# The routing phase of a fused attention and mixture-of-experts kernel: the exponential of the gate moved from ScalarE to GpSimd, and the head of each step put ahead of its front

## The chip, the cores and the metric

The kernel runs on one core of a Trainium2 chip. Its time is the device time of one execution in microseconds (us): before the change the median of three runs is 2028.47 us (2026.20 to 2030.62). A core has five engines that run their own instruction streams and meet only through semaphores: TensorE (PE, with its weight loads as PEld), VectorE (DVE), ScalarE (ACT), GpSimd (POOL) and SyncE (SP). Each engine executes its own stream in order, so an instruction that waits holds back all that stands behind it on that engine.

## The reference, cut to what matters

The model is a chain of four layers on 4096 tokens of width 128 (64 batches of 64). Layers 0 to 2 and the attention of layer 3 aren't touched. The last part of layer 3 is a mixture of eight experts, of which each token takes its two best:

```python
def _fuse_moe(x, ln_g, ln_b, rw, rb, fc1_w, fc1_b, fc2_w, fc2_b):
    h = _ln(x, ln_g, ln_b)
    logits = h @ rw.T + rb
    vals, idx = jax.lax.top_k(logits, K)          # K = 2 of E = 8
    gates = jax.nn.softmax(vals, axis=-1)
    ...
    mixed = (gathered * gates_f[..., None]).sum(axis=1).reshape(x.shape)
    return x + mixed
```

With two values the softmax is one exponential: with gap = second − first, the second gate is exp(gap) / (1 + exp(gap)) and the first 1 / (1 + exp(gap)).

## The kernel before, in words

The program runs in eight phases (PHASES, L1808): L0, feed-forward, attention, feed-forward, L2, attention, then ROUTE and MOE. All engines meet at a barrier after each (`meet`, L260). The change is in ROUTE alone, functions `route_pool`, `route_tensor`, `route_vector` and `route_scalar`. ROUTE prepares, for every token and each of its two experts, a row of 130 numbers (128 values, the token's number, the gate) and scatters it to the list of its expert in DRAM (`expert_rows`). MOE then loads those lists, expert by expert.

ROUTE goes over 8 quads, each of four tiles of 128 tokens. `walk` (L85) writes the steps out: two opening steps, a loop of three turns with two steps each, two closing steps. A step n has two parts, both of which occur in all but the outer steps. Its **head** works on quad n + 2:

- DVE normalises the quad's four tiles from X into the row buffer `rows_out[u]` (L1598, four instructions).
- PE transposes them into PSUM (L1526), ACT applies gain and bias into `h_T` (L1641) and copies the normalised rows for the second expert (L1645).
- POOL writes the token numbers into the rows (L1491).

Its **front** works on quad m = n + 1:

- PE multiplies `h_T` with the router's weights (L1506, four products).
- DVE adds the bias (L1545), takes the top values (L1550), the gap (L1553) and the indices (L1555, L1558). ACT takes exp(gap) (L1637). DVE goes on with the denominator (L1560), the hits (L1563), the gates (L1567, L1572) and the counts. PE forms the prefix sums that number the rows (L1513 to L1519), and DVE turns them into the row numbers `slots` (L1581 to L1591).
- POOL scatters the quad's rows by those numbers: eight indirect DMAs, one per tile and expert (L1485 in the trace, L1484 to L1487 in the text), on the semaphore `rows_scattered{v}`.

There are only two row buffers, u = n mod 2 for the head and v = 1 − u for the front. Quads n and n + 2 share buffer u. So the head for n + 2 may write only when the scatters of quad n have landed: on DVE (L1594), on ACT (L1644) and on POOL (L1490) the head waits for `rows_scattered{u}` to reach 128·(k + 1). That count holds all scatters of buffer u up to quad n = 2k + u, and these are issued in the front of step n − 1, one step earlier.

Before the change each engine but ACT runs the front of its step first and the head after it. ACT has the exponential first, then the head.

Of the kernel before, what the change touches and what calls it, by code (L numbers as in the profile page):

```python
# [29 lines left out]
U32 = mybir.dt.uint32  # L30
# [4 lines left out]
P = 128  # L35
S = 64
D = 128
# [111 lines left out]
def build(nc, a, out):  # L149
# [7 lines left out]
    with ctx:  # L157
# [1276 lines left out]
        top = carve((QT, NE))  # L1434
        gap = carve((QT,))
        gap_exp = carve((QT,))
        gap_den = carve((QT,))
        top_at_f = carve((2, QT))
        hit = carve((2, QT, NE))
# [30 lines left out]
            return len(ROUTING) * (quads - 1) + ROUTING.index(name) + 1  # L1470

        def route_pool(e, c):
            e.wait_ge(sem("rows_blank"), 16 * (NT + NTOK // BLANKS))

            def step(k, u, head, front, back):
                n = 2 * k + u
                m, v = n + 1, 1 - u
                if front:
                    wait_alone(e, sem("rows_numbered"), m + 1)
                    wait_alone(e, sem("rows_doubled"), m + 1)  # L1480
                    wait_alone(e, sem("routing"), routed("gate1", m + 1))
                    wait_alone(e, sem("routing"), routed("slots", m + 1))
                    for i in range(2):
                        for t in range(QT):  # L1484
                            e.indirect_dma_start(  # L1485
                                out=expert_rows, out_offset=bass.IndirectOffsetOnAxis(ap=slots[:, v, i, t:t + 1], axis=0),
                                in_=rows_out[:, v, i, t], in_offset=None).then_inc(sem(f"rows_scattered{v}"), 16)  # L1487
                if head:
                    if not opening(k):
                        wait_alone(e, sem(f"rows_scattered{u}"), 128 * (k + 1))  # L1490
                    e.tensor_copy(rows_out[:, u, :, :, D].bitcast(U32),  # L1491
                                  ids[:, 0:2 * NT].rearrange("p (i t) -> p i t", i=2)[:, :, bass.ds(QT * (n + 2), QT)])\
                        .then_inc(sem("rows_numbered"), 1)
            walk(e, NQ, step)
            for u in range(2):
                e.wait_ge(sem(f"rows_scattered{u}"), 128 * NQ // 2)

        def route_tensor(e, c):
            def step(k, u, head, front, back):
                n = 2 * k + u  # L1500
                m, v = n + 1, 1 - u
                if front:
                    e.wait_ge(sem("moe_hT_kept"), m + 1)
                    wait(e, sem("routing"), routed("logits", m))
                    for t in range(QT):
                        ins = e.matmul(PS[:, 1, NE * t:NE * t + NE], h_T[:, v, P * t:P * t + P], w_router[:, :],  # L1506
                                       start=True, stop=True)
                    ins.then_inc(sem("moe_logits_done"), 1)
                    e.wait_ge(sem("routing"), routed("both", m + 1))
                    wait(e, sem("routing"), routed("carry", m))  # L1510
                    wait(e, sem("routing"), routed("place", m))
                    o = PS[:, 2, 0:QT * NE]
                    e.matmul(o, before_tok[:, :], both[:, v].rearrange("p t x -> p (t x)"), start=True, stop=False,  # L1513
                             skip_group_check=True)
                    for t in range(QT - 1):
                        e.matmul(o[:, NE * (t + 1):].rearrange("p (t x) -> p t x", x=NE), all_ones,
                                 both[:, v, t].unsqueeze(1).to_broadcast([P, QT - 1 - t, NE]), start=False, stop=False,
                                 skip_group_check=True)
                    e.matmul(o.rearrange("p (t x) -> p t x", x=NE), all_ones,  # L1519
                             carry[:, v].unsqueeze(1).to_broadcast([P, QT, NE]), start=False, stop=True,  # L1520
                             skip_group_check=True).then_inc(sem("moe_prefix_done"), 1)
                if head:
                    e.wait_ge(sem("moe_normed"), n + 3)
                    wait(e, sem("moe_hT_kept"), n + 2)
                    for t in range(QT):
                        ins = e.transpose(PS[:, 0, P * t:P * t + P], rows_out[:, u, 0, t, 0:D], ident[:, :])  # L1526
                    ins.then_inc(sem("moe_transposed"), 1)
            e.wait_ge(sem("moe_ones"), 1)
            walk(e, NQ, step)
            e.wait_ge(sem("routing"), routed("carry", NQ))  # L1530
            e.matmul(PS[:, 3, 0:NE], all_ones, carry[:, NQ % 2], start=True, stop=True).then_inc(sem("moe_counted"), 1)

        def route_vector(e, c):
# [6 lines left out]
            def step(k, u, head, front, back):  # L1540
                n = 2 * k + u
                m, v = n + 1, 1 - u
                if front:
                    e.wait_ge(sem("moe_logits_done"), m + 1)
                    e.tensor_tensor(logits, PS[:, 1, 0:QT * NE].rearrange("p (t x) -> p t x", t=QT),  # L1545
# [43 lines left out]
                    e.tensor_reduce(slots_f, picked, AX.X, ALU.add).then_inc(sem("routing"), 1)  # L1589
                    e.wait_ge(sem("routing"), routed("slots_f", m + 1))  # L1590
                    e.tensor_copy(slots[:, v], slots_f).then_inc(sem("routing"), 1)  # L1591
                if head:
                    if not opening(k):
                        wait_alone(e, sem(f"rows_scattered{u}"), 128 * (k + 1))  # L1594
                        wait_alone(e, sem("moe_transposed"), n + 1)
                    for t in range(QT):
                        at = bass.ds(QT * (n + 2) + t, 1)
                        ins = e.tensor_scalar(rows_out[:, u, 0, t, 0:D], X[:, at].rearrange("p a d -> p (a d)"),  # L1598
                                              tile_mean[:, at], tile_inv_std[:, at], ALU.subtract, ALU.mult)
                    ins.then_inc(sem("moe_normed"), 1)  # L1600
            walk(e, NQ, step)

            made = [0]
# [27 lines left out]
        def route_scalar(e, c):  # L1631
            def step(k, u, head, front, back):
                m = 2 * k + u + 2
                if front:
                    e.wait_ge(sem("routing"), routed("gap", m))
                    wait(e, sem("routing"), routed("gate1", m - 1))
                    e.activation(gap_exp, gap, ACT.Exp).then_inc(sem("moe_gap_exp"), 1)  # L1637
                if head:
                    e.wait_ge(sem("moe_transposed"), m + 1)
                    wait(e, sem("moe_logits_done"), m - 1)  # L1640
                    e.activation(h_T[:, u], PS[:, 0], ACT.Identity, bias=col("moe_b"), scale=col("moe_g"))\  # L1641
                        .then_inc(sem("moe_hT_kept"), 1)
                    if not opening(k):
                        wait_alone(e, sem(f"rows_scattered{u}"), 128 * (k + 1))  # L1644
                    e.activation(rows_out[:, u, 1, :, 0:D], rows_out[:, u, 0, :, 0:D], ACT.Copy)\  # L1645
                        .then_inc(sem("rows_doubled"), 1)
# [298 lines left out]
```

## Time and profile before

| | before |
|---|---|
| time, median of 3 runs | 2028.47 us |
| the profiled execution: its time | 2030.62 us |
| the profiled execution: its span | 2029.1 us |
| busy: PE, DVE, ACT, POOL | 82%, 68%, 56%, 47% of the span |
| ROUTE, from its first instruction to the start of its last scatter | 1700.83 us to 1803.37 us |
| POOL's first scatter of quad 0, of quad 7 | 1712.77 us, 1794.50 us |

The span is the stretch from the first instruction to the last of the profiled execution, and its own time is 1.5 us more. A timeline row gives an instruction's start and length in microseconds. In brackets stands how long the engine had been idle before it and what ended that, where it was idle. "issue" there is idle time for which the profile shows no wait. The shares of busy time are averages over eight phases with different limits, so that for this change only the stretch of ROUTE says anything.

### The profile page before, as it was taken

What the parts mean: (1) busy time and instruction counts of PE and PEld (TensorE: products, weight loads), DVE (VectorE), ACT (ScalarE), POOL (GpSimd) and SP (SyncE); (2) the same over time, 40 slices, a digit from 0 to 9 for tenths busy, and PEclk for the clock granted to TensorE, in tenths of its full rate; (3) what the DMA queues carried; (4) which work ended last, traced back from release to release, by engine and by line L of the source; (5) the groups of instructions that cost most, each with busy time, mean ns of one, the idle gap of its engine ahead of it and who ended that gap; (6) DMA issues with size and microseconds to landing.
All of it is one profiled execution on the core that took longest, in us unless ns stands there. A gap on an engine that the chain in (4) does not pass through costs nothing. (4 is left out here: it accounts for less than half of the span.)

```text
span 2029.1 us, 56439 instructions
## 1 busy us (share of the span) xinstructions
PE 1658.9 (82%) x17626; PEld 1291.2 (64%) x17626; DVE 1376.8 (68%) x4296; ACT 1144.0 (56%) x3299; POOL 959.4 (47%) x1434
## 2 busy tenths in 40 slices
PE   5899999999996879998888765369998885439882
PEld 5788888888884756666666652146666664337771
DVE  2677777777776568787777547867787774328773
ACT  1577777777773345666665322247777773117771
POOL 1434444443433434556666423434444443646773
PEclk9999999999998989999999785779999996559996
DMA  6766666666660032220000000000000000126665
GB/s 184 147 152 151 151 145 143 157 144 150 151 149 25 0 133 96 94 81 16 16 16 13 1 0 1 0 4 0 0 6 11 12 12 11 46 96 199 211 209 157
DMA packets 214507, 166.84 MB, mean 82 GB/s; under 512 B 27344, under 2 KB 188496, under 8 KB 214160
## 3 DMA queue, kind: packets, MB, share of 16 engines
q1 hardware_dynamic: 205840, 142.85, 28.3%
q0 software_dynamic: 8576, 22.88, 3.3%
q8 instruction: 45, 0.74, 0.2%
q14 instruction: 46, 0.38, 0.1%
HBM read 91.92 MB, written 73.76 MB: 82 GB/s over the span
## 5 line engine op out<-in xcount | busy, mean ns | idle before, releaser
L842 POOL TENSOR_TENSOR sb_work<-sb_work,sb_cols 128x512 f32<-128x512 f32 x128 | 134.4, 1050 | 299.2 <-ACT sb_work L1056 191.0
L701 ACT ACTIVATE sb_probs<-sb_probs,sb_work 128x128 f32<-128x128 f32 x512 | 198.7, 407 | 114.4 <-DVE sb_work L626 114.4
L983 DVE TENSOR_REDUCE sb_work<-PS 128x8 f32<-128x512 f32 x256 | 175.1, 684 | 53.1 <-PE PS L883 53.0
L280 POOL TENSOR_SCALAR sb_next_var_eps<-sb_next_moments 128x1 f32<-128x1 f32 (+1 forms) x184 | 43.4, 236 | 321.5 <-DVE sb_next_moments L275 321.3
L1021 ACT ACTIVATE sb_work<-sb_work 128x512 f32<-128x512 f32 x256 | 161.2, 630 | 56.0 <-DVE sb_work L985 55.8
L861 PE MATMUL PS<-sb_ident,sb_work 128*128 128x128 f32 x1024 | 165.2, 285 | 33.6 <-ACT sb_work L1021 28.2
L985 DVE TENSOR_TENSOR sb_work<-PS,sb_work 128x512 f32<-128x512 f32 x256 | 176.9, 691 | 8.8
L861 PEld LDWEIGHTS PS<-sb_ident,sb_work 128*128 128x128 f32 x1024 | 114.7, 143 | 68.5 <-ACT sb_work L1021 55.2
L906 PE MATMUL PS<-sb_v_ones,sb_work 128*64 128x18 f32 x4096 | 144.7, 214 | 1.9 <-ACT sb_work L1027 1.8
L906 PEld LDWEIGHTS PS<-sb_v_ones,sb_work 128*64 128x64 f32 x4096 | 132.2, 139 | 19.6 <-issue 7.3
L1027 ACT ACTIVATE sb_work<-PS 128x512 f32<-128x512 f32 x256 | 139.4, 595 | 4.9 <-PE PS L861 1.7
L430 POOL TENSOR_TENSOR sb_work<-sb_rel_bias,sb_work 128x2064 f32<-128x2064 f32 x32 | 134.9, 4216 | 5.3 <-POOL sb_work L428 4.2
L284 POOL TENSOR_TENSOR sb_tile_inv_std<-sb_next_var_eps,sb_half_power 128x1 f32 (+3 forms) x184 | 121.0, 658 | 8.5 <-issue 0.4
L1797 POOL DMA_INDIRECT expert_outs<-sb_work x92 | 100.9, 1096 | 47.0 <-issue 34.6
L554 PE MATMUL PS<-sb_VO,sb_pkvT 128*128 128x128 f32 x1024 | 119.9, 275 | 0.6 <-ACT sb_pkvT L712 0.6
L554 PEld LDWEIGHTS PS<-sb_VO,sb_pkvT 128*128 128x128 f32 x1024 | 116.9, 192 | 2.7 <-ACT sb_pkvT L712 2.7
L535 PE MATMUL PS<-sb_probsT,sb_kv_in 128*128 128x512 f32 x256 | 115.7, 594 | 2.7 <-DVE sb_x_lo L662 1.7
L626 DVE CUSTOM_DVE_ANT_0 sb_probs<-PS,sb_work 128x128 f32<-128x128 f32 x512 | 112.4, 284 | 7.5 <-DMA sb_work<-rel_scratch 7.5
L1039 ACT ACTIVATE sb_work<-PS,sb_cols 128x128 f32<-128x128 f32 x128 | 55.2, 456 | 93.7 <-PE PS L899 48.1
L701 ACT ACTIVATION_READ_ACCUMULATOR sb_probs<-sb_probs,sb_work 128x1 f32 x512 | 105.2, 205 | 0.0
L641 DVE TENSOR_TENSOR sb_work<-PS,sb_work 128x512 f32<-128x512 f32 x128 | 82.1, 683 | 34.0 <-PE PS L569 28.7
L734 ACT ACTIVATE sb_work<-PS 128x512 f32<-128x512 f32 x128 | 76.3, 599 | 45.8 <-PE PS L1147 35.1
(273 smaller groups left out, 4472.7 us busy)
## 6 DMA issues: line engine op xcount, KB each, us to landing
rel_scratch<-sb_work SPq DMA_DIRECT2D x64, 516.0 KB, 7.7
sb_work<-rel_scratch SPq DMA_DIRECT2D x64, 512.0 KB, 6.6
expert_rows<-sb_blank SPq DMA_DIRECT2D x36, 520.0 KB, 2.9
sb_w_up<-expert_halves SPq DMA_DIRECT2D x23, 512.0 KB
sb_w_down<-expert_halves SPq DMA_DIRECT2D x23, 512.0 KB
expert_halves<-sb_e_halves POOLq DMA_DIRECT2D x16, 512.0 KB, 5.8
sb_work<-expert_rows SPq DMA_DIRECT2D x23, 260.0 KB, 3.5
sb_e_raw<-e_W POOLq DMA_DIRECT2D x16, 256.0 KB, 6.8
```

The source lines that it names most:

```text
L284: e.tensor_tensor(inv_std[:, bass.ds(t0, tiles)], var_eps[:, 0:tiles], half_power[:, 0:tiles], ALU.pow)\
L430: e.tensor_tensor(masked_bias, rel_bias[:, :, :], mask_f.unsqueeze(1).to_broadcast([P, H, KL + 1]), ALU.add)\
L535: e.matmul(PS[:, (j + 1) % 4], kv_in[:, u, b], probsT[:, 8 * G:8 * G + 8, S * b:S * b + S], start=True, stop=True).then_inc(sem("l0_pkv_do ...
L554: ins = e.matmul(PS[:, 3, 0:D], pkvT[:, j], VO[:, j], start=(j == 0), stop=(j == H - 1))
L701: ins = e.activation(probs[:, j], probs[:, j], ACT.Exp, bias=neg_max[:, j:j + 1], scale=-1.0, accum_out=row_sum[:, j:j + 1])
L842: e.tensor_tensor(k_masked[:, u], k_sb[:, u].rearrange("p (b k) -> p b k", b=2).unsqueeze(2) .to_broadcast([P, 2, 4, S]), col("place").uns ...
L861: ins = e.transpose(PS[:, 4 + j, i * P:i * P + P], att_probs[:, u, 8 * j + 2 * i:8 * j + 2 * i + 2], ident[:, :])
L906: ins = e.matmul(values[S * b:S * b + S, 2 * i:2 * i + 2], att_probsT[:, i, S * b:S * b + S], v_ones[:, u, b, 2 * i:2 * i + 2], start=True ...
L983: e.tensor_reduce(top, mine, AX.X, ALU.max).then_inc(sem("att_max_ready"), 1)
L985: e.tensor_tensor(by_group(att_probs[:, v])[:, 2 * j:2 * j + 2], mine, top.unsqueeze(3).to_broadcast([P, 2, 4, S]), ALU.subtract)\
L1021: e.activation(att_probs[:, v, 8 * j:8 * j + 8], att_probs[:, v, 8 * j:8 * j + 8], ACT.Exp, scale=front["scale"]).then_inc(sem("att_exp_do ...
L1027: e.activation(att_probsT[:, 4 * j:4 * j + 4].rearrange("p i q -> p (i q)"), PS[:, 4 + j], ACT.Copy)\
```

## The change

DVE and POOL run the head of a step as a whole ahead of its front. On PE the router's products stay first, then the head's transposes come, and then the prefix sums. ACT loses the exponential. POOL computes it, as e to the power gap (`euler` is a buffer filled once with e), between its head and its scatters:

```diff
         def route_pool(e, c):
+            e.memset(euler, float(np.e)).then_inc(sem("moe_euler"), 1)
+            e.wait_ge(sem("moe_euler"), 1)
...
+                if head:
+                    if not opening(k):
+                        wait_alone(e, sem(f"rows_scattered{u}"), 128 * (k + 1))
+                    e.tensor_copy(rows_out[:, u, :, :, D].bitcast(U32),
...
+                        .then_inc(sem("rows_numbered"), 1)
                 if front:
+                    e.wait_ge(sem("routing"), routed("gap", m + 1))
+                    wait(e, sem("routing"), routed("gate1", m))
+                    e.tensor_tensor(gap_exp, euler, gap, ALU.pow).then_inc(sem("moe_gap_exp"), 1)
                     wait_alone(e, sem("rows_numbered"), m + 1)
...
-                if head:
-                    if not opening(k):
-                        wait_alone(e, sem(f"rows_scattered{u}"), 128 * (k + 1))
-                    e.tensor_copy(rows_out[:, u, :, :, D].bitcast(U32),
...
         def route_tensor(e, c):
...
                     ins.then_inc(sem("moe_logits_done"), 1)
+                if head:
+                    e.wait_ge(sem("moe_normed"), n + 3)
...
+                    ins.then_inc(sem("moe_transposed"), 1)
+                if front:
                     e.wait_ge(sem("routing"), routed("both", m + 1))
...
         def route_vector(e, c):
...
+                if head:
+                    if not opening(k):
+                        wait_alone(e, sem(f"rows_scattered{u}"), 128 * (k + 1))
+                        wait_alone(e, sem("moe_transposed"), n + 1)
...
+                    ins.then_inc(sem("moe_normed"), 1)
                 if front:
                     e.wait_ge(sem("moe_logits_done"), m + 1)
...
-                if head:
-                    if not opening(k):
-                        wait_alone(e, sem(f"rows_scattered{u}"), 128 * (k + 1))
...
         def route_scalar(e, c):
...
-                if front:
-                    e.wait_ge(sem("routing"), routed("gap", m))
-                    wait(e, sem("routing"), routed("gate1", m - 1))
-                    e.activation(gap_exp, gap, ACT.Exp).then_inc(sem("moe_gap_exp"), 1)
```

The blocks that move are the same in both places. The lines of the changed file are named by its own numbers below.

On POOL the loop of ROUTE reads before, for its first step (L1485 is the scatter, L1491 the copy of the token numbers, L71 and the other ISA and REGISTER_ALU rows are waits and their registers):

```order
L90 UNCONDITIONAL_BRANCH
L90 ISA
L71 ISA [waits is_rows_numbered,is_rows_doubled]
L71 REGISTER_ALU [waits is_routing]
L1485 DMA expert_rows<-sb_work,sb_slots 36864x130 [waits is_routing]
L1485 DMA expert_rows<-sb_work,sb_slots 36864x130 x7
L71 ISA
L1491 ISA [waits is_rows_scattered0]
L1491 COPY sb_work<-sb_ids 128x8
```

In the changed program the same loop opens so (L1484 is the copy, L1490 the power, L1497 the scatter):

```order
L90 UNCONDITIONAL_BRANCH
L90 ISA
L1484 ISA [waits is_rows_scattered0]
L1484 COPY sb_work<-sb_ids 128x8
L1488 ISA
L71 ISA [waits is_routing]
L1490 TENSOR_TENSOR sb_work<-sb_work 128x4 [waits is_routing]
L71 REGISTER_ALU [waits is_rows_numbered,is_rows_doubled]
L71 REGISTER_ALU [waits is_routing]
L1497 DMA expert_rows<-sb_work,sb_slots 36864x130 [waits is_routing]
L1497 DMA expert_rows<-sb_work,sb_slots 36864x130 x7
```

The wait for the landed scatters of buffer 0 stood behind the eight scatters of the other buffer; now it stands ahead of them, and the power stands between.

On DVE, before, the end of a front (L1591 writes the slots), the wait of the head and the first of its four normalising instructions:

```order
L1589 TENSOR_REDUCE sb_work<-sb_work 128x8 [waits is_routing]
L1590 REGISTER_ALU
L1591 CAST sb_slots<-sb_work 128x8 [waits is_routing]
L71 ISA
L1598 ISA [waits is_rows_scattered0,is_moe_transposed]
L1598 REGISTER_ALU
L1598 TENSOR_SCALAR sb_work<-sb_X,sb_tile_mean,sb_tile_inv_std 128x128
L1598 ISA
```

And in the changed program the second step of the loop, from the end of the front before it (L1607 writes the slots, L1556 normalises, L1561 opens the next front):

```order
L1607 CAST sb_slots<-sb_work 128x8 [waits is_routing]
L1556 ISA [waits is_rows_scattered1,is_moe_transposed]
L1556 ISA
L1556 TENSOR_SCALAR sb_work<-sb_X,sb_tile_mean,sb_tile_inv_std 128x128
L1556 ISA
L1556 REGISTER_ALU
L1556 TENSOR_SCALAR sb_work<-sb_X,sb_tile_mean,sb_tile_inv_std 128x128
L1556 ISA
L1556 REGISTER_ALU
L1556 TENSOR_SCALAR sb_work<-sb_X,sb_tile_mean,sb_tile_inv_std 128x128
```

In both programs the front's last instruction is followed by the head's wait. What has moved is the quad whose scatters the wait names. The slots just written are those of quad m of the step that ends. Before, the wait behind them belongs to the same step and names the other buffer, quad m − 1. In the change it belongs to the next step and names the buffer of quad m itself, whose scatters POOL can start only now.

## Rows read from the trace of the kernel before

**Rows 1.** The windows view, routing phase and next one: us, busy time (count), clock, DMA.

```profile
1700.80:1712.77 11.97, 5.31 (x22) 4.71 (x22) 5.52 (x38) 1.50 (x3) 0.20 (x1) 0.50 0.00 0
1712.77:1794.50 81.73, 37.65 (x156) 33.34 (x156) 30.97 (x226) 10.53 (x21) 55.57 (x64) 0.50 0.14 46
...
1812.20:1823.20 11.00, 6.15 (x18) 4.61 (x19) 0.19 (x1) 5.16 (x7) 2.54 (x2) 0.52 0.85 270
```

**Rows 2.** The timeline of POOL, routing: start us, us, engine, line, operation [idle before <-releaser].

```profile
1697.72 0.22 POOL L280 TENSOR_SCALAR sb_next_var_eps<-sb_next_moments 128x1 f32<-128x1 f32 x1 [5.02 <-DVE sb_next_moments L275]
...
1712.77 1.14 POOL L1485 DMA_INDIRECT expert_rows<-sb_work,sb_slots  x1 [11.64 <-DVE sb_slots L1591]
...
1721.82 0.96 POOL L1485 DMA_INDIRECT expert_rows<-sb_work,sb_slots  x1 [0.30 <-issue]
1722.77 0.22 POOL L1491 COPY sb_work<-sb_ids 128x8 uint32<-128x8 uint32 x1
1724.12 0.98 POOL L1485 DMA_INDIRECT expert_rows<-sb_work,sb_slots  x1 [1.13 <-issue]
...
1745.51 0.96 POOL L1485 DMA_INDIRECT expert_rows<-sb_work,sb_slots  x1 [0.30 <-issue]
...
1747.80 0.98 POOL L1485 DMA_INDIRECT expert_rows<-sb_work,sb_slots  x1 [1.12 <-DVE sb_slots L1591]
...
1760.02 0.98 POOL L1485 DMA_INDIRECT expert_rows<-sb_work,sb_slots  x1 [2.17 <-DVE sb_slots L1591]
...
1768.89 0.96 POOL L1485 DMA_INDIRECT expert_rows<-sb_work,sb_slots  x1 [0.30 <-issue]
...
1794.50 0.98 POOL L1485 DMA_INDIRECT expert_rows<-sb_work,sb_slots  x1 [0.96 <-DVE sb_slots L1591]
```

**Rows 3.** The timeline of DVE in the same stretch.

```profile
1697.37 0.18 DVE L275 BATCH_NORM_AGGREGATE sb_next_moments<-sb_next_stats 128x2 f32<-128x6 f32 x1
...
1724.88 1.12 DVE L1598 TENSOR_SCALAR sb_work<-sb_X,sb_tile_mean,sb_tile_inv_std 128x128 f32 x4 [2.14 <-DMA expert_rows<-sb_work,sb_slots]
...
1736.05 1.11 DVE L1598 TENSOR_SCALAR sb_work<-sb_X,sb_tile_mean,sb_tile_inv_std 128x128 f32 x4 [0.20 <-issue]
1741.19 0.19 DVE L1545 TENSOR_TENSOR sb_work<-PS,sb_rows 128x32 f32<-128x32 f32 x1 [4.03 <-PE PS L1506]
...
1741.89 0.17 DVE L1553 TENSOR_TENSOR sb_work<-sb_work 128x4 f32<-128x4 f32 x1
...
1742.73 0.16 DVE L1560 TENSOR_SCALAR sb_work<-sb_work 128x4 f32<-128x4 f32 x1
...
1746.84 0.17 DVE L1591 CAST sb_slots<-sb_work 128x8 uint32<-128x8 f32 x1
1748.29 1.12 DVE L1598 TENSOR_SCALAR sb_work<-sb_X,sb_tile_mean,sb_tile_inv_std 128x128 f32 x4 [1.28 <-DMA expert_rows<-sb_work,sb_slots]
...
1771.81 1.12 DVE L1598 TENSOR_SCALAR sb_work<-sb_X,sb_tile_mean,sb_tile_inv_std 128x128 f32 x4 [1.32 <-DMA expert_rows<-sb_work,sb_slots]
...
1789.51 0.16 DVE L1560 TENSOR_SCALAR sb_work<-sb_work 128x4 f32<-128x4 f32 x1
...
1793.39 0.17 DVE L1591 CAST sb_slots<-sb_work 128x8 uint32<-128x8 f32 x1
```

**Rows 4.** The timeline of PE and ACT in one turn of the same stretch.

```profile
1737.22 1.11 PE L1526 MATMUL PS<-sb_ident,sb_work 128*128 128x128 f32 x4 [2.38 <-DVE sb_work L1598]
...
1742.17 0.20 ACT L1637 ACTIVATE sb_work<-sb_work 128x4 f32<-128x4 f32 x1 [2.50 <-DVE sb_work L1553]
```

**Rows 5.** The groups view of POOL by form: busy us, mean ns | idle before.

```profile
L284 POOL TENSOR_TENSOR sb_tile_inv_std<-sb_next_var_eps,sb_half_power 128x4 f32 x16 | 17.4, 1087 | 0.3
```

**Rows 6.** Line L1280: count, duration ns min/median/max, first and last start.

```profile
L1280 POOL TENSOR_TENSOR sb_work<-sb_work,sb_half_power x8: 1032/1035/1485, 1237.2 to 1324.3; 128x4 f32<-128x4 f32 x8
```

**Rows 7.** Line L1485, the scatters: who waited for them, and time to landing.

```profile
  DVE sb_work L1598: 4.7, 3
...
DMA to landing us min/median/max: 2.3/2.3/3.4
```

More of the change, by code:

```diff
@@ L1436, in build @@
         gap_exp = carve((QT,))
+        euler = carve((QT,))
         gap_den = carve((QT,))
@@ L1477, in step @@
                 m, v = n + 1, 1 - u
+                if head:
+                    if not opening(k):
+                        wait_alone(e, sem(f"rows_scattered{u}"), 128 * (k + 1))
+                    e.tensor_copy(rows_out[:, u, :, :, D].bitcast(U32),
+                                  ids[:, 0:2 * NT].rearrange("p (i t) -> p i t", i=2)[:, :, bass.ds(QT * (n + 2), QT)])\
+                        .then_inc(sem("rows_numbered"), 1)
                 if front:
+                    e.wait_ge(sem("routing"), routed("gap", m + 1))
+                    wait(e, sem("routing"), routed("gate1", m))
+                    e.tensor_tensor(gap_exp, euler, gap, ALU.pow).then_inc(sem("moe_gap_exp"), 1)
                     wait_alone(e, sem("rows_numbered"), m + 1)
@@ L1487, in step @@
                                 in_=rows_out[:, v, i, t], in_offset=None).then_inc(sem(f"rows_scattered{v}"), 16)
-                if head:
-                    if not opening(k):
-                        wait_alone(e, sem(f"rows_scattered{u}"), 128 * (k + 1))
-                    e.tensor_copy(rows_out[:, u, :, :, D].bitcast(U32),
-                                  ids[:, 0:2 * NT].rearrange("p (i t) -> p i t", i=2)[:, :, bass.ds(QT * (n + 2), QT)])\
-                        .then_inc(sem("rows_numbered"), 1)
             walk(e, NQ, step)
@@ L1508, in step @@
                     ins.then_inc(sem("moe_logits_done"), 1)
+                if head:
+                    e.wait_ge(sem("moe_normed"), n + 3)
+                    wait(e, sem("moe_hT_kept"), n + 2)
+                    for t in range(QT):
+                        ins = e.transpose(PS[:, 0, P * t:P * t + P], rows_out[:, u, 0, t, 0:D], ident[:, :])
+                    ins.then_inc(sem("moe_transposed"), 1)
+                if front:
                     e.wait_ge(sem("routing"), routed("both", m + 1))
@@ L1521, in step @@
                              skip_group_check=True).then_inc(sem("moe_prefix_done"), 1)
-                if head:
[L1523 to L1527, printed above, removed]
             e.wait_ge(sem("moe_ones"), 1)
@@ L1542, in step @@
                 m, v = n + 1, 1 - u
+                if head:
+                    if not opening(k):
+                        wait_alone(e, sem(f"rows_scattered{u}"), 128 * (k + 1))
+                        wait_alone(e, sem("moe_transposed"), n + 1)
+                    for t in range(QT):
+                        at = bass.ds(QT * (n + 2) + t, 1)
+                        ins = e.tensor_scalar(rows_out[:, u, 0, t, 0:D], X[:, at].rearrange("p a d -> p (a d)"),
+                                              tile_mean[:, at], tile_inv_std[:, at], ALU.subtract, ALU.mult)
+                    ins.then_inc(sem("moe_normed"), 1)
                 if front:
@@ L1591, in step @@
                     e.tensor_copy(slots[:, v], slots_f).then_inc(sem("routing"), 1)
-                if head:
-                    if not opening(k):
-                        wait_alone(e, sem(f"rows_scattered{u}"), 128 * (k + 1))
[L1595 to L1600, printed above, removed]
             walk(e, NQ, step)
```

## The prediction

> **What bounds the kernel now.** I read the page first: no engine is busy for the whole span, and the chain that ended last lies in the last phase, so the page says nothing of ROUTE. The windows view comes next. From the first scatter of quad 0 to that of quad 7 pass 81.73 us, in which POOL is busy 55.57, PE 37.65, DVE 30.97 and ACT 10.53 [rows 1]. That is 81.73 / 7 = 11.68 us for a quad. TensorE's granted clock is 0.50 here, its lower level of 1.2 GHz, and is still 0.52 when the experts' phase starts, so there is no high clock in this stretch that a longer wait could lose [rows 1].
>
> Then the timelines of POOL and DVE, side by side. POOL starts eight scatters in 8.87 us (1760.02 to 1768.89) and needs at least 2.30 us from the start of the last to the start of the next quad's first (1721.82 to 1724.12, with the copy in between and no wait for slots) [rows 2]: a floor of 8.87 + 2.30 = 11.17 us. The other loop runs through four engines: DVE's front, its head, PE's transposes, ACT, PE's router products, and back. Here the profile shows what matters for the change: three times DVE sits idle ahead of its head (L1598), 4.7 us in all, and the releaser is the landing of the scatters [rows 3, 7]. This is the wait on the row buffer. It costs little, since it stands behind a front, by whose end the scatters of the other buffer are nearly through.
>
> **What the new order does to a turn.** The head's wait keeps its count, 128·(k + 1), but now stands ahead of the front of the same step. Its scatters are those of quad n, and these POOL issued at the end of step n − 1. So DVE can't start the front of quad n + 1 before quad n has landed, and POOL can't scatter quad n + 1 before DVE has its slots. With two buffers nothing is left to overlap: scatter, landing, head and front stand in one line. Queued behind the waiting head on DVE is the whole front, for which POOL waits; queued behind the same wait on POOL are the copy, the power and the eight scatters.
>
> The line, for quads 1 to 6 (steps n = 0 to 5, those that have a head with a wait), from first scatter to next first scatter:
>
> - eight scatters, first start to last start: 8.87 us [rows 2].
> - last start to DVE's head: 1721.82 to 1724.88, 1745.51 to 1748.29, 1768.89 to 1771.81, that is 3.06, 2.78 and 2.92, mean 2.92 [rows 2, 3]. In all three DVE was idle and released by just this landing, so landing, semaphore and address registers are all in it. Lower bound: the 2.3 us to landing [rows 7] and 0.17 of wake-up (below), 2.47; upper 3.06.
> - the head on DVE: 1.12 [rows 3], and 0.1 to the front's first instruction, my estimate between nothing and the 0.30 that POOL idles between two scatters [rows 2]: 1.22.
> - the front, from L1545 to the end of L1591: 1741.19 to 1747.01, 5.82 [rows 3]. The router's products don't delay it: their `h_T` was made a step earlier, and PE issues them right behind the prefix sums of the quad before.
> - the power instead of the exponential. ACT's took 0.20 [rows 4] and was hidden: the gap was there at 1742.06, and DVE asked for the result at 1742.73, behind the index search [rows 3], 0.67 later. POOL reacts to DVE in 0.17 (end of L275 at 1697.55, L280 at 1697.72) [rows 2, 3]. A power of 128x4 takes 1.035 at the median of L1280 and 1.087 as mean of L284 [rows 5, 6]; I take 1.04. With 0.17 again for the way back, DVE goes on 0.17 + 1.04 + 0.17 − 0.67 = 0.71 later. Below, the same rows allow 0.6 (no time for the way back); above, the longest L1280 of 1.485 gives 1.16.
> - slots to first scatter: 1747.01 to 1747.80, 0.79 [rows 2, 3].
>
> Sum: 8.87 + 2.92 + 1.22 + 5.82 + 0.71 + 0.79 = 20.33 us, 8.65 more than before, six times: 51.9 us.
>
> Here a page of the Trainium skill, "DMA: Bandwidth & Descriptors", section "Anatomy of one DMA — SWDGE (gpsimd) path", would have a transfer done after about 2.0 us plus bytes / 436e3. For a scatter of 128 rows of 520 bytes that is an estimate of 2.15 us, and with it in place of 2.92 the sum would come out 4.6 us lower. The trace's 2.3 us to landing is near the page; the row that ends at DVE's own start has the reaction in it too, and stays in the sum.
>
> **The last quad and the first.** Step n = 6 has no head, so quad 7 doesn't wait for a landing. But its power stands on POOL behind quad 6's scatters. From first to first scatter: 8.87, the last scatter's own 0.96, 0.17 to the power, 1.04, 0.17 back; then from DVE's L1560 to the end of the slots 4.05 (1789.51 to 1793.56), and 0.94 to the scatter (1794.50) [rows 2, 3]. Sum 16.20, 4.52 more than 11.68. Quad 0 has only the power: 0.71 more. What else moves is hidden: DVE normalises quad 1 in the time in which it waits for the first router products anyway. PE's transposes (1.11) [rows 4] come ahead of the prefix sums, but between products and prefix lies DVE's way from L1545 to the hits, of which the part up to L1560 alone is 1.54 (1741.19 to 1742.73) [rows 3], and 2.25 with the power. The memset of e is off the line, and ACT has nothing that anyone waits for longer.
>
> Total: 51.9 + 4.5 + 0.7 = 57.1 us. Behind the last scatter everything is as before, only later. On the profiled execution (2030.62 us) that gives 2087.7; on the median of the runs (2028.47 us, 2.15 less) **2085.6 us**.
>
> What the new order gains is in there: before, transposes, ACT and router products lay between head and front (the head's start at 1736.05 to the front's at 1741.19 in one turn [rows 3]), and now they lie beside the scatters. It can't pay, as the turn was only 11.68 − 11.17 = 0.51 above POOL's floor.
>
> **Rivals.**
>
> - *The landing doesn't bind* (the counts are met a buffer earlier than I read them). Then the power on POOL is the next thing: it stands behind the scatters of the quad before in every step, and DVE's front needs it. Each turn becomes 16.20, and the time 2028.47 + 7 × 4.52 + 0.71 = 2060.8. For it: the landing takes only 2.3 us. Against it: the count itself, and three rows in which DVE is released by this wait.
> - *PE's transposes get in the way of the prefix sums*, 1.11 for each of six turns, 6.7 us: 2092.3. For it: they now stand between products and prefix. Against it: they start with the head's end, and the hits come more than 2.25 us after that.
> - *Not slower.* The head leaves the chain, and POOL's floor decides the turn: 7 × 0.51 = 3.6 us less, 2024.9. This needs the wait to be met already when DVE comes to its head, and the power to run before POOL's scatters of the quad before. It would win from the point at which landing and power together cost less than 0.51 a turn. For it: DVE is busy only 38% of the stretch, and the profile shows DVE waiting 4.0 us a turn for the router. Against it: in the order of the changed program the power stands behind the eight scatters.
> - That the change doesn't do what it says: the orders of both programs show the moves, so this has no part of the chances.
>
> **How the numbers follow.** The forecast has 87%, the first rival 6%, the second 4%, the third 3%. The forecast's own bounds: landing 2.47 instead of 2.92 takes 2.7 off, no gap behind the head 0.6, the way back 0.8; the longest power adds 3.6, the largest gap 1.2, the longest landing 0.8. With the 2.2 us by which runs of the kernel before stray from their median, that is 2079 to 2093, which holds the second rival too. About 0.2%, some 4 us, is what a measurement of this kernel can tell from no change: slower by more than that 97%, within 2%, faster 1%; the third rival, with 3.6 us of gain, lies mostly within.
>
> **What would show it.** First scatters about 20.3 us apart for quads 1 to 6 and 16.2 for the last. POOL idle some 10 us a turn ahead of its first scatter, released by DVE's slots or the landing. Each of DVE's heads from quad 2 on released by the scatters' landing, about 2.9 us after the last one's start. The power 1.04 us long, with DVE idle ahead of its denominator until it ends. The expert phase unchanged in length. Wrong would be turns near 16 (the landing doesn't bind) or near 11 to 12 (neither binds), or a power far from 1 us.

## The result, and the profile after

The changed kernel takes 2080.24 us (median of four runs, 2080.02 to 2085.61), the kernel before, in the runs beside it, 2027.34. The ratio is 1.0266, with a 95% interval from 1.0244 to 1.0288: 52.9 us slower, where 57.1 were forecast. The profiled execution took 2078.70 us, with a span of 2077.1.

The windows view of the changed kernel shows where it went. The stretches are those of [rows 1]: from ROUTE's first instruction to the first scatter of quad 0, from there to the first scatter of quad 7, and the start of the experts' phase. The columns are the stretch, its length, busy time of PE, PEld, DVE, ACT and POOL with counts, granted clock, DMA share and GB/s:

```profile
1698.08:1710.44 12.36, 7.92 (x34) 7.05 (x34) 5.65 (x38) 2.59 (x4) 1.45 (x4) 0.50 0.00 0
1710.44:1845.23 134.79, 33.45 (x144) 30.41 (x144) 30.37 (x224) 7.78 (x12) 62.86 (x70) 0.50 0.08 28
...
1862.00:1873.00 11.00, 5.26 (x15) 3.92 (x16) 0.00 (x0) 4.24 (x6) 2.54 (x2) 0.50 0.80 238
```

The middle stretch grew from 81.73 us to 134.79, by 53.06. DVE's work in it is the same (busy 30.37 against 30.97). POOL's grew by 7.3 us, which are the seven powers (62.86 against 55.57). All the rest that grew is idle time, on every engine. The first stretch grew from 11.94 (1700.83 to 1712.77) to 12.38, by 0.44: ROUTE's first instruction, on DVE, starts at 1698.06, 0.02 ahead of the first window. The clock is at its lower level in both profiles (0.50). The spans of the two profiles differ by 48.0 only, since in the profile of the change the phases ahead of ROUTE end 2.77 us earlier, and from the last scatter's start to the end pass 222.96 us instead of 225.73. Over the thirteen profiles of this case, in which these parts run the same instructions, the second figure lies anywhere from 221.0 to 226.5. So I read what ROUTE costs from its own stretch and the time from the interval.

The timeline of POOL, changed kernel, from the end of quad 1's scatters to the start of quad 3's (columns as in [rows 2]). L1497 is the scatter, L1484 the copy, L1490 the power:

```profile
1739.52 0.96 POOL L1497 DMA_INDIRECT expert_rows<-sb_work,sb_slots  x1 [0.30 <-issue]
1742.04 0.20 POOL L1484 COPY sb_work<-sb_ids 128x8 uint32 x1 [1.56 <-DMA expert_rows<-sb_work,sb_slots]
1744.17 1.04 POOL L1490 TENSOR_TENSOR sb_work<-sb_work 128x4 f32<-128x4 f32 x1 [1.93 <-DVE sb_work L1569]
1750.24 1.04 POOL L1497 DMA_INDIRECT expert_rows<-sb_work,sb_slots  x1 [5.03 <-DVE sb_slots L1607]
...
1759.16 0.96 POOL L1497 DMA_INDIRECT expert_rows<-sb_work,sb_slots  x1 [0.30 <-issue]
1761.68 0.20 POOL L1484 COPY sb_work<-sb_ids 128x8 uint32 x1 [1.56 <-DMA expert_rows<-sb_work,sb_slots]
1763.99 1.04 POOL L1490 TENSOR_TENSOR sb_work<-sb_work 128x4 f32<-128x4 f32 x1 [2.12 <-DVE sb_work L1569]
1770.07 1.05 POOL L1497 DMA_INDIRECT expert_rows<-sb_work,sb_slots  x1 [5.04 <-DVE sb_slots L1607]
```

And of DVE in the same turn. L1556 is the head, L1561 to L1607 the front:

```profile
1742.19 1.12 DVE L1556 TENSOR_SCALAR sb_work<-sb_X,sb_tile_mean,sb_tile_inv_std 128x128 f32 x4 [12.40 <-DMA expert_rows<-sb_work,sb_slots]
1743.22 0.18 DVE L1561 TENSOR_TENSOR sb_work<-PS,sb_rows 128x32 f32<-128x32 f32 x1
...
1743.92 0.17 DVE L1569 TENSOR_TENSOR sb_work<-sb_work 128x4 f32<-128x4 f32 x1
...
1745.24 0.17 DVE L1576 TENSOR_SCALAR sb_work<-sb_work 128x4 f32<-128x4 f32 x1 [0.40 <-POOL sb_work L1490]
...
1749.27 0.17 DVE L1607 CAST sb_slots<-sb_work 128x8 uint32<-128x8 f32 x1
1761.92 1.12 DVE L1556 TENSOR_SCALAR sb_work<-sb_X,sb_tile_mean,sb_tile_inv_std 128x128 f32 x4 [12.48 <-DMA expert_rows<-sb_work,sb_slots]
```

DVE sits idle for 12.40 and 12.48 us ahead of the head, and what ends it is the landing of the scatters that POOL has just issued. Before, the same wait cost at most 2.14 [rows 3]. The view of the head's line has the sum of its idle time by releaser, and that of the scatters' line the time to landing:

```profile
  DMA expert_rows<-sb_work,sb_slots: 75.3, 6
```

```profile
DMA to landing us min/median/max: 2.3/2.3/2.5
```

75.3 us in six waits, against 4.7 in three [rows 7]. The first scatters of the eight quads start 20.16, 19.64, 19.83, 19.69, 19.98, 19.69 and 15.80 us apart. The mean of the first six is 19.83, where 20.33 was forecast, and the last 15.80, where 16.20 was.

### The profile page after: what moved, and what is told of

It reads as the page before. It is cut to its first block and busy times, and to the rows that moved or that the text cites. A ratio compares the mean times of both kernels' runs of the same rounds, so it can differ in the third digit from the quotient of the medians.

```text
span 2077.1 us, 56431 instructions
## 1 busy us (share of the span) xinstructions
PE 1656.3 (80%) x17626; PEld 1290.7 (62%) x17626; DVE 1377.0 (66%) x4296; ACT 1139.2 (55%) x3291; POOL 960.6 (46%) x1443
## 5 line engine op out<-in xcount | busy, mean ns | idle before, releaser
L1800 POOL DMA_INDIRECT expert_outs<-sb_work x92 | 94.7, 1029 | 50.4 <-issue 39.7
```

## The experiments

The change holds two causes, and the prediction put both into one sum: the landing's wait ahead of the front, and the power behind the scatters of the quad before. The rivals said that the one or the other doesn't count. In the diffs "before" and "change" stand for the two kernels. A turn is the time from one quad's first scatter to the next one's; the turn of quad 1 is the one that ends with its first scatter. The kernel before took 11.79 us as mean of the turns of quads 1 to 6, and 11.68 over all seven. "Written out" means that the steps of ROUTE stand one after the other, with constants in place of the loop and its registers.

| kernel | time, us | ratio to the kernel before, 95% interval | turns of quads 1 to 6; quad 7 |
|---|---|---|---|
| before | 2027.34 | | 11.16 to 12.52; 11.01 |
| change | 2080.24 | 1.0266, 1.0244 to 1.0288 | 19.64 to 20.16; 15.80 |
| order only | 2067.52 | 1.0217, 1.0200 to 1.0234 | 19.07 to 19.39; 10.11 |
| power only | 2056.70 | 1.0154, 1.0138 to 1.0171 | 16.10 to 16.56; 15.92 |
| head first on POOL alone | 2028.76 | 1.0017, 1.0007 to 1.0027 | 12.40 to 12.68; 10.67 |
| head first on DVE alone | 2065.49 | a single run, no interval | 19.07 to 19.39; 11.01 |
| change, written out | 2077.63 | 1.0254, 1.0232 to 1.0276 | 19.13 to 19.27; 15.79 |
| change, three buffers | 2056.90 | 1.0153, 1.0131 to 1.0175 | 16.02 to 16.04; 15.79 |
| order only, three buffers | 2013.50 | 0.9942, 0.9924 to 0.9960 | 10.18 to 10.38; 10.12 |
| the same, numbers by DVE | 2014.26 | 0.9951, 0.9934 to 0.9968 | 10.09 to 10.28; 10.10 |
| before, written out | 2027.24 | 0.9993, 0.9978 to 1.0009 | 11.01 to 11.85; 10.99 |
| before, three buffers | 2022.76 | 0.9979, 0.9966 to 0.9993 | 11.01 to 11.20; 11.11 |
| the same, head first on POOL alone | 2016.49 | 0.9976, 0.9962 to 0.9991 | 10.41 to 10.68; 10.60 |

The kernel before, run again beside each set, stood at 2022.1 to 2027.4 us, so that only ratios compare kernels of different rows, and each ratio is to the kernel before of its own set.

### The two causes, each alone

Order only:

```diff
--- change
+++ order only
         def route_pool(e, c):
-            e.memset(euler, float(np.e)).then_inc(sem("moe_euler"), 1)
...
-                    e.tensor_tensor(gap_exp, euler, gap, ALU.pow).then_inc(sem("moe_gap_exp"), 1)
...
         def route_scalar(e, c):
+                if front:
...
+                    e.activation(gap_exp, gap, ACT.Exp).then_inc(sem("moe_gap_exp"), 1)
```

> The order of the changed kernel on POOL, PE and DVE, but the exponential back on ACT at its old place. My theory (the head's wait for the landing stands ahead of the front and puts scatter, landing, head and front in one line): the turns of quads 1 to 6 stay long, 19.83 us as measured after the change less the 0.48 that the power adds to a front, 19.35. Quad 7 has no head and no power before it, so its turn falls to POOL's floor of about 11.2. Time 2027.3 + 6 x 7.67 - 0.5 = 2073. The rival that the power on POOL is the main cost: turns near 11.7, time 2024 to 2030.

Measured: 2067.52 us, ratio 1.0217 (1.0225 expected), turns of 19.07 to 19.39 (19.35 expected). The long line is the order's. Quad 7 missed its expectation: 10.11 where POOL's floor of about 11.2 was expected, the first sign that the floor was taken too high. The rows of its POOL and DVE:

```profile
1746.43 0.98 POOL L1492 DMA_INDIRECT expert_rows<-sb_work,sb_slots  x1 [7.54 <-DVE sb_slots L1602]
...
1755.29 0.95 POOL L1492 DMA_INDIRECT expert_rows<-sb_work,sb_slots  x1 [0.30 <-issue]
1757.79 0.20 POOL L1482 COPY sb_work<-sb_ids 128x8 uint32 x1 [1.55 <-DMA expert_rows<-sb_work,sb_slots]
```

```profile
1738.87 1.11 DVE L1551 TENSOR_SCALAR sb_work<-sb_X,sb_tile_mean,sb_tile_inv_std 128x128 f32 x4 [12.29 <-DMA expert_rows<-sb_work,sb_slots]
...
1758.04 1.12 DVE L1551 TENSOR_SCALAR sb_work<-sb_X,sb_tile_mean,sb_tile_inv_std 128x128 f32 x4 [12.39 <-DMA expert_rows<-sb_work,sb_slots]
```

DVE waits 12.29 and 12.39 us for the landing here too, with the exponential back on ACT.

Power only:

```diff
--- before
+++ power only
         def route_pool(e, c):
...
                 if front:
+                    e.wait_ge(sem("routing"), routed("gap", m + 1))
+                    wait(e, sem("routing"), routed("gate1", m))
+                    e.tensor_tensor(gap_exp, euler, gap, ALU.pow).then_inc(sem("moe_gap_exp"), 1)
                     wait_alone(e, sem("rows_numbered"), m + 1)
...
         def route_scalar(e, c):
-                if front:
...
-                    e.activation(gap_exp, gap, ACT.Exp).then_inc(sem("moe_gap_exp"), 1)
```

> The order of the kernel before on every engine, with the power on POOL ahead of the scatters of its quad and nothing left of the exponential on ACT. My theory: the power stands behind the eight scatters of the quad before and DVE's front waits for it, so every turn becomes 8.9 (scatters) + 0.96 + 0.2 (copy) + some 0.6 (waits) + 1.04 + 4.9 (denominator to first scatter) = 16.5 us; time 2027.3 + 7 x 4.8 + 0.5 = 2061. The rival that only the power's own 1.04 instead of 0.20 counts: at most 0.5 to 0.8 a turn, 2031 to 2033.

Measured: 2056.70 us, ratio 1.0154, turns of 16.10 to 16.56 (16.5 expected). The power costs 4.5 us a turn, as mean of all seven, though it takes 1.04, because of where it stands. On POOL and DVE (L1484 is the power, L1497 the copy, L1491 the scatter, L1566 the denominator):

```profile
1743.47 1.04 POOL L1491 DMA_INDIRECT expert_rows<-sb_work,sb_slots  x1 [5.01 <-DVE sb_slots L1597]
...
1752.40 0.96 POOL L1491 DMA_INDIRECT expert_rows<-sb_work,sb_slots  x1 [0.30 <-issue]
1753.36 0.21 POOL L1497 COPY sb_work<-sb_ids 128x8 uint32 x1
1753.52 1.04 POOL L1484 TENSOR_TENSOR sb_work<-sb_work 128x4 f32<-128x4 f32 x1
1759.67 1.06 POOL L1491 DMA_INDIRECT expert_rows<-sb_work,sb_slots  x1 [5.11 <-DVE sb_slots L1597]
```

```profile
1754.60 0.17 DVE L1566 TENSOR_SCALAR sb_work<-sb_work 128x4 f32<-128x4 f32 x1 [4.87 <-POOL sb_work L1484]
```

The power starts behind the last scatter and the copy, and by its end DVE has sat idle 4.87 us ahead of its denominator. In the change the two causes overlap. Over the turns of quads 1 to 6, against 11.79, the order alone costs 7.4 us a turn, the power alone 4.4, both together 8.0 (19.17, 16.22 and 19.83 as means). In the line of the landing POOL is free when the gap comes, and the power adds 0.66.

### Which engine's place for the wait

Both start from the kernel before and take one engine's function from the order-only kernel: the block `if head:` ahead of the block `if front:`.

```diff
--- before
+++ head first on POOL alone (the same move in route_vector: on DVE alone)
         def route_pool(e, c):
...
+                if head:
+                    if not opening(k):
+                        wait_alone(e, sem(f"rows_scattered{u}"), 128 * (k + 1))
...
                 if front:
...
-                if head:
...
```

> The kernel before, with the head ahead of the front on POOL alone (copy of the numbers before the scatters); exponential on ACT, DVE, PE and ACT in the old order. My theory: POOL now waits for the landing of its own last scatter, about 2.5 us from its start, then copy 0.2 and waits 0.8, so from last start to first start 3.5 instead of 2.3: turns of 12.4 us, time 2027.3 + 7 x 0.72 = 2032. DVE's loop stays hidden behind that. The rival that the wait on POOL is what puts everything in one line: turns of 19 and 2073.

> The kernel before, with the head ahead of the front on DVE alone; exponential on ACT, POOL and PE in the old order. My theory: DVE's place for the wait is enough for the whole line: turns of 19.2 to 19.4 us for quads 1 to 6 and about 11.2 for quad 7, time about 2073. The rival that POOL's or PE's new order is needed for it: turns under 13, time 2024 to 2036.

Measured: on POOL alone turns of 12.40 to 12.68, as expected, and a ratio of 1.0017 (1.0007 to 1.0027), some 3.4 us where I had put 5; on DVE alone turns of 19.07 to 19.39, those of the order-only kernel, and 11.01 for quad 7 (11.2 expected). This rests on the turns of its profile, as the kernel was run once. DVE's place is enough for the whole line, and POOL's wait by itself costs 0.7 us a turn (12.52 against 11.79). It also answers the rival of the prediction on PE's transposes: with PE in the old order the mean turn is 19.20, with PE in the new order, in the order-only kernel, 19.17. PE's new order alone wasn't tried: its transposes would wait for a head that DVE runs only behind a front that needs PE's prefix sums.

### The third buffer

The landing's wait can't be left out, but it can be made to ask for an earlier quad. Three row buffers and three sets of slots do that. The steps are written out for it instead of a loop, which is why the change written out with two buffers is the control. Written out, DVE's head also leaves out its second wait, the one for PE's transposes.

```diff
--- change, written out
+++ change, three buffers
-        NBUF = 2
+        NBUF = 3
...
                     if n + 2 >= NBUF:
                         wait_alone(e, sem(f"rows_scattered{(n + 2) % NBUF}"), 128 * ((n + 2) // NBUF))
```

> The changed kernel with the steps of ROUTE written out instead of a loop, two row buffers as before: the control for the three runs beside it, which need the steps written out. My theory: nothing but the registers' work goes, a few tenths of a microsecond a turn; turns of 19.2 to 19.8 for quads 1 to 6 and 15.6 for quad 7, time 1 to 4 us under the changed kernel. The rival that the loop and its registers carry a good part of the 19.8: turns under 18.

> The changed kernel with steps written out and three row buffers (and three sets of slots), so that the head for quad n + 2 waits for the landing of quad n - 1 instead of n; order and power as in the change. My theory: the landing is met when DVE and POOL come to it, and what is left is the power behind the scatters of the quad before: turns of 15.8 to 16.3 in all seven, as in the run with the power alone, time about 2054 to 2058 by today's level of the kernel before (2024.8). The rival that the wait for two buffers isn't the cause of the long line: turns stay at 19 to 20, time 2075.

Measured: written out, turns of 19.13 to 19.27, 0.65 us less than with the loop in the mean, and 2077.63 us (the ratios, 1.0254 and 1.0266, can't be told apart); with three buffers 16.02 to 16.04, and 2056.90. The one number took 3.1 us off each turn, and what is left is the turn of the run with the power alone. On DVE of the three-buffer kernel the head (L1563) starts right behind the slots, and the wait is at the denominator (L1583):

```profile
1743.63 0.17 DVE L1614 CAST sb_slots<-sb_work 128x8 uint32<-128x8 f32 x1
1743.72 1.12 DVE L1563 TENSOR_SCALAR sb_work<-sb_X,sb_tile_mean,sb_tile_inv_std 128x128 f32<-128x128 f32 x4
...
1755.83 0.17 DVE L1583 TENSOR_SCALAR sb_work<-sb_work 128x4 f32<-128x4 f32 x1 [9.46 <-POOL sb_work L1498]
```

The wait for the landing is gone; the power now holds DVE for 9.46 us.

With the exponential on ACT as well neither is left:

> As the one before, but with the exponential on ACT: head first, three row buffers. My theory: neither landing nor power binds, and the new order has only its gain: POOL's floor of about 11.2 a turn, of which the steps written out may take some tenths; time 2024.8 - 7 x 0.5 = 2021, faster than the kernel before by 2 to 5 us. The rival that head first costs something also without the wait: turns of 12 and more, time 2027 or above.

Measured: 2013.50 us, ratio 0.9942 (0.9924 to 0.9960), turns of 10.18 to 10.38. It beats both kernels, by 0.6% against the kernel before. The direction was expected, but not the size: 2021 us was expected, and against the kernel before a turn is 1.5 us shorter instead of 0.5. Part of that is the writing out and the third buffer, which the controls below take apart.

### Where POOL's floor came from

The prediction took POOL's floor as 11.17 us. The mean turn of 10.21 says that it was too high; the kernel before itself has one turn below it, the 11.01 of quad 7. First I looked for the difference in the copy itself:

```diff
--- order only, three buffers
+++ the same, numbers by DVE
         def route_pool(e, c):
...
-                if head:
...
-                    e.tensor_copy(rows_out[:, (n + 2) % NBUF, :, :, D].bitcast(U32),
...
         def route_vector(e, c):
...
                     ins.then_inc(sem("moe_normed"), 1)
+                    e.tensor_copy(rows_out[:, (n + 2) % NBUF, :, :, D].bitcast(U32),
...
```

> As the one before, and the copy of the token numbers (POOL's part of the head) done by DVE behind its normalisation. POOL then has only scatters and their waits. My theory: of the 2.3 us from last to first start the copy's 0.2 and its wait and register work go, about 1 us; turns of about 10.2, time 2024.8 - 7 x 1.5 = 2014. The rival that the time between two quads' scatters is not the copy but the waits for slots and rows: turns stay near 11, 2020.

Measured: turns of 10.09 to 10.28 and 2014.26 us. The numbers are those of my theory, but its reason falls: the kernel beside it, with the copy on POOL, is already at 10.2, so moving the copy took 0.09 off a turn (with scatters 1.26 us apart throughout, eight take 10.1, and that is all of the turn), and the times can't be told apart (0.9951 and 0.9942, with intervals that overlap).

Then the two controls in the old order:

```diff
--- before
+++ before, written out (with NBUF = 3: before, three buffers)
-            walk(e, NQ, step)
+            walk_flat(e, NQ, step)
...
-        rows_out = carve((2, 2, QT, ROW), quad_end)
+        NBUF = 2
+        rows_flat = carve((NBUF * 2, QT, ROW), quad_end)
...
```

> The kernel before with the steps of ROUTE written out, two row buffers, front first, exponential on ACT: what writing out alone is worth. The three-buffer run with the head first had turns of 10.19, 1.5 under the kernel before, where I had expected 0.5; its scatters followed each other 1.32 us from last to first start instead of the 2.3 that I took for POOL's floor. Theory A (the loop's registers and branches are in that 2.3, and in DVE's way): turns of about 11.0, time 2020 to 2022. Theory B (the loop costs nothing, the 2.3 was the way from late slots to the scatter): turns stay at 11.5 to 11.7, time 2024 to 2026.

> The kernel before with the steps written out and three row buffers, front first, exponential on ACT: the buffer without the new order. Theory A (what the head-first order gains is the way over PE and ACT taken out of DVE's loop, 10.64 us in the one turn before that stood outside the loop): turns of 10.6 to 10.9, time 2017 to 2020. Theory B (the third buffer alone does it, the order is worth nothing): turns of 10.2, time 2013.5 as in the three-buffer run with the head first.

Measured: written out, turns alternate between some 11.0 and 11.7 to 11.85, with a mean of 11.35; the time, 0.9993 of the kernel before, shows no difference. Theory A had the size of half of the turns only. With three buffers they are 11.01 to 11.20, 11.08 in the mean: not 10.2 (B), and above the 10.6 to 10.9 of A too. So something else holds at 11.1, and the timeline of POOL names it. Before, three buffers (on POOL L1499 is the copy, L1493 the scatter; on DVE L1599 writes the slots, 2.30 us before their scatter starts, so that they aren't what it waits for):

```profile
1743.09 0.17 DVE L1599 CAST sb_slots<-sb_work 128x8 uint32<-128x8 f32 x1
```

```profile
1744.38 0.21 POOL L1499 COPY sb_work<-sb_ids 128x8 uint32<-128x8 uint32 x1
1745.56 0.98 POOL L1493 DMA_INDIRECT expert_rows<-sb_work,sb_slots  x1 [0.96 <-POOL sb_work L1499]
...
1755.39 0.21 POOL L1499 COPY sb_work<-sb_ids 128x8 uint32<-128x8 uint32 x1
1756.57 0.98 POOL L1493 DMA_INDIRECT expert_rows<-sb_work,sb_slots  x1 [0.96 <-POOL sb_work L1499]
```

Order only, three buffers (L1490 the copy, L1500 the scatter):

```profile
1747.91 0.20 POOL L1490 COPY sb_work<-sb_ids 128x8 uint32<-128x8 uint32 x1
1748.28 0.98 POOL L1500 DMA_INDIRECT expert_rows<-sb_work,sb_slots  x1 [0.16 <-issue]
...
1758.09 0.22 POOL L1490 COPY sb_work<-sb_ids 128x8 uint32<-128x8 uint32 x1
1758.46 0.98 POOL L1500 DMA_INDIRECT expert_rows<-sb_work,sb_slots  x1 [0.16 <-issue]
```

In the old order the copy for quad n + 2 stands behind the scatters of quad n + 1, and the next instruction is the scatter of quad n + 2, which waits for that copy: 0.96 us pass from its end. In the new order the scatter waits for a copy that was made a quad earlier, and 0.16 pass. To test this I moved POOL's head alone:

```diff
--- before, three buffers
+++ the same, head first on POOL alone
         def route_pool(e, c):
...
+                if head:
+                    if n + 2 >= NBUF:
...
                 if front:
...
-                if head:
...
```

> Three row buffers, steps written out, front first on DVE and PE, exponential on ACT, and the head first on POOL alone. With the front first everywhere the three-buffer kernel had turns of 11.08, in which POOL sat idle 0.96 us between its copy of the numbers and the first scatter, released by that copy: in the old order the copy just made is the one that the next scatter waits for. Theory A (that wait is why 11.08 didn't go lower; in the new order the copy is a quad ahead of its scatter): no such idle time, turns fall to DVE's loop through PE and ACT, 10.5 to 10.7, time 3 to 4 us under the three-buffer kernel with the front first. Theory B (the gain to 10.19 came from DVE's and PE's order): turns stay at 11.0 to 11.1.

Measured: turns of 10.41 to 10.68, almost all 10.6, and a ratio of 0.9976 (0.9962 to 0.9991). DVE's slots (L1599) and POOL's copy and scatter:

```profile
1747.85 0.24 DVE L1599 CAST sb_slots<-sb_work 128x8 uint32<-128x8 f32 x1
```

```profile
1748.12 0.21 POOL L1489 COPY sb_work<-sb_ids 128x8 uint32<-128x8 uint32 x1
1748.87 1.02 POOL L1499 DMA_INDIRECT expert_rows<-sb_work,sb_slots  x1 [0.55 <-issue]
```

The idle 0.96 has become 0.55, and now the slots bind: the scatter starts 0.78 after they are written, as behind late slots elsewhere, and they are written every 10.6 us. That is DVE's loop through PE and ACT. Theory A holds for the turns. The 3 to 4 us of time that it gave can't be read: the two ratios, 0.9979 and 0.9976, come from different sets and are the same within their intervals, while the stretch from quad 0's first scatter to quad 7's fell from 77.59 to 74.16 us. In the loop the matter is less clear: with POOL's head first and two buffers, 0.88 us pass between copy and scatter although nothing is left to wait for. Whether that is the registers' work in the loop stays open.

So the 11.68 us a turn of the kernel before come down in steps: 11.35 written out, 11.08 with the third buffer, 10.59 with POOL's head first, 10.21 with the whole order. The order's own share, beside its control, is 0.87 us a turn.

## Why the prediction was right, and where it was off

- *DVE can't start a front before the quad before has landed.* Shown: six waits of 75.3 / 6 = 12.6 us on average in the change, the same turns with DVE's order alone, and the wait gone with a third buffer.
- *The power stands behind the scatters where there is no head*, quad 7. Shown: 15.80 against 16.20 forecast, and with the power alone all turns are of that kind. The power starts with the end of quad 6's scatters, and DVE waits 9.45 us for it:

```profile
1839.35 1.04 POOL L1490 TENSOR_TENSOR sb_work<-sb_work 128x4 f32<-128x4 f32 x1
```

```profile
1840.43 0.17 DVE L1576 TENSOR_SCALAR sb_work<-sb_work 128x4 f32<-128x4 f32 x1 [9.45 <-POOL sb_work L1490]
```

  The 0.40 too much is in three reactions: to the power (0.02 for 0.17), back (0.04 for 0.17), and from the slots to the scatter (0.79 for 0.94).
- *The sum.* 19.83 against 20.33. As means of the six turns: the eight scatters took 8.94 (forecast 8.87); last scatter to head 2.78, from 2.65 to 2.96 (2.92); the head to the front 1.03 (1.22); the front with the power 6.28 (6.53), of which DVE's idle time for the power is 0.40 to 0.50 (0.71); slots to scatter 0.80 (0.79). The largest miss is the power, 0.25 too dear: POOL starts it 0.07 to 0.18 after the gap and DVE's denominator follows its end by 0.03 to 0.04, where the sum had 0.17 for each way. Even its lower bound was too high: without the way back the terms give 0.54 and not 0.6, and 0.40 to 0.50 was measured. The head was 0.2 too dear since I put 0.1 between head and front where the rows show the front starting 0.09 before the head's end. The landing was 0.14 too dear, and why it comes in somewhat below the three rows of the kernel before stays open.
- *The landing's own price.* The last scatter of a quad and the head that it releases, in the change written out:

```profile
1738.91 0.95 POOL L1505 DMA_INDIRECT expert_rows<-sb_work,sb_slots  x1 [0.30 <-issue]
```

```profile
1741.28 1.11 DVE L1563 TENSOR_SCALAR sb_work<-sb_X,sb_tile_mean,sb_tile_inv_std 128x128 f32<-128x128 f32 x4 [12.09 <-DMA expert_rows<-sb_work,sb_slots]
```

  On the 2.92 the Trainium skill, "DMA: Bandwidth & Descriptors", "Anatomy of one DMA — SWDGE (gpsimd) path", would have had an estimate of 2.15. The trace agrees with it as far as the landing goes (2.3 us at the median, before and after). DVE's own start comes 2.65 to 2.96 us behind the last scatter's in the loop and 2.37 to 2.49 written out (1738.91 to 1741.28 above), so that some 0.3 to 0.4 of it belong to the loop with its registers and to DVE's second wait, which aren't told apart.
- *First quad 0.71, hidden parts.* Measured 0.44 in the first stretch. The second head on DVE cost nothing that shows there, and PE's transposes ahead of the prefix sums nothing in the turns (19.20 without, 19.17 with them).
- *What the new order gains is at most 0.51 a turn, 3.6 us in all.* This step failed, though it didn't touch the sum. The floor of 11.17 held the way from the copy to its own scatter, which the new order takes away. Written out and with three buffers, the order alone takes a turn from 11.08 to 10.21, by 0.87, and the stretch from quad 0's first scatter to quad 7's by 6.1 us. The third rival's mechanism was real, only under its condition, and its price was too small by a factor of 1.7.
- *The first rival* (2060.8 us if the landing didn't bind) came out with its condition made true: 2056.90 with three buffers, by turns of 16.02 to 16.04 against 16.20.
- The range of 2079 to 2093 held the time near its lower end: every term that missed but that of the scatters was too dear. By the stretches, ROUTE costs 53.5 us more, where the forecast's own bounds began at 57.1 − 4.1 = 53.0. The bound for the landing covered what was measured. That of the head, no gap behind it, was passed by the overlap of 0.09, and that of the power as said above.

## What to carry to other kernels

When a wait moves ahead of other work on an in-order engine, ask which work it names and whether that work can start at all before what now stands behind the wait: with two buffers, "wait for buffer u" ahead of the front named the scatters that had only just been issued, and DVE, POOL and PE fell into one line. A small operation on an engine that issues long queues of DMAs can cost its place and not its length: 1.04 us of power cost 4.5 us a turn behind the scatters, and 0.66 where POOL was idle anyway. And a reorder that loses may hold a gain that another buffer sets free; here order and third buffer together, written out, gave 0.6%, while the order with two buffers lost 2.2% and the third buffer in the old order gave 0.2%.

## What the runs showed of the hardware that I had not expected

- An indirect DMA on POOL whose last wait is met late starts 0.77 to 0.98 us after the release (slots to scatter 0.80 in the change, copy to scatter 0.96 with three buffers in the old order). With all waits met it started 0.16 us after the copy ahead of it in the kernel written out with three buffers and the new order, but 0.88 in the loop with POOL's head first. The power on POOL started 0.07 to 0.18 after DVE's gap, and DVE's denominator 0.03 to 0.04 after the power's end.
- The loop with its registers, together with DVE's second wait, costs 0.65 us a turn in the change's line (19.83 with the loop, 19.18 as mean of the turns written out). In the kernel before the turns fall from 11.68 to 11.35 in the mean, and the time shows nothing (ratio 0.9993).
